# Causal zeroes by GpSimd, wide maxima for batch 0, and a new order of SyncE's loads in an attention stage

### What is the reference?

```python
q, k, v = (_heads(q), _heads(k), _heads(x))
scores = jnp.einsum('bhqd,bhkd->bhqk', q, k) * scale
causal = jnp.tril(jnp.ones((t, t), dtype=bool))
scores = jnp.where(causal, scores, -jnp.inf)
y_ar = jnp.einsum('bhqk,bhkd->bhqd', jax.nn.softmax(scores, axis=-1), v)
e = v[:, :, 1:, :] - y_ar[:, :, :-1, :]
...
ma = jnp.where(jnp.tril(jnp.ones((t - 1, t - 1), dtype=bool)), ma, 0.0)
y_ma = jnp.einsum('bhqk,bhkd->bhqd', ma, e)
```

### Which lines change?

- The mask matmul (`add_k_bf`) is taken out of `scores`. GpSimd instead zeroes the forbidden places of the exponentials in SBUF with `affine_select` (`clear_late`), three instructions per set, over 1, 2 and 1 tiles of 128x512; `answers` also waits for that.
- The ten tiles of a set are put into units in another order, the answers run in the order of keys 0, 3, 2, 1, and the maxima of the next batch are spread over the units as 1, 3, 1, 2, 3.
- From tile 12 on, the maxima of batch 0 are taken two tiles at a time from two-bank buffers (`wide_scores`, `wide_maxima`).
- SyncE issues a set of exponentials before the set of maxima, where both are due. For batch 0, ScalarE issues the first set of exponentials and its row of maxima; the load of the values and its wait are earlier, and the second set's load is later.
- ScalarE's Exp table is readied before `max_t(0)`, and `stay_awake` before the attention has 8 matmuls and not 12.

```diff
@@ -104,8 +104,12 @@
 EXP_PAIRS = [(kt, qt) for kt in range(NT) for qt in range(kt, NT)]
-DIAGONAL = [EXP_PAIRS.index((t, t)) for t in range(NT)]
-LAST_OF_UNIT = [EXP_PAIRS[2 * i + 1][0] for i in range(NPAIR // 2)]
+EXP_UNITS = [((0, 0), (0, 1)), ((0, 2), (0, 3)), ((2, 2), (3, 3)), ((1, 1), (2, 3)), ((1, 2), (1, 3))]
+ANSWER_ORDER = [0, 2, 3, 1]
+READY_AT = [max(i for i, unit in enumerate(EXP_UNITS) for kt, qt in unit if kt == t) for t in range(NT)]
+LAST_OF_UNIT = [max(ANSWER_ORDER.index(kt) for kt, qt in unit) for unit in EXP_UNITS]
+CLEARED_UNITS = [i for i, unit in enumerate(EXP_UNITS) if any(kt == qt for kt, qt in unit)]
+MAX_BESIDE = [(1, 0, 0), (1, 1, 1), (1, 0, 0), (1, 0, 1), (1, 0, 2)]
 NM, NX, NG_X = NS * NPAIR, NS * NPAIR // 2, NPAIR // 2
@@ -120,6 +124,16 @@
+        slot_of = {pair: n for n, pair in enumerate(EXP_PAIRS)}
+
+        def unit_slots(i):
+            a, b = (slot_of[pair] for pair in EXP_UNITS[i])
+            return banks[:, a:b + 1:b - a]
+
+        def diagonal_slots(i):
+            a = [slot_of[pair] for pair in EXP_UNITS[i] if pair[0] == pair[1]]
+            return banks[:, a[0]:a[-1] + 1:max(a[-1] - a[0], 1)]
+
         s = {n: ctx.enter_context(nc.semaphore("s_" + n)) for n in SEMS}
@@ -129,9 +143,11 @@
         pair = [psum(f"pair{i}", [P, 2, 512]) for i in range(2)]
-        accum = [psum(f"accum{i}", [P, 512]) for i in range(2)]
-        turn = [psum(f"turn{i}", [P, 512]) for i in range(2)]
-        max_banks = [turn[1], accum[1]]
+        max_pair = psum("max_pair", [P, 2, 512])
+        max_banks = [max_pair[:, i] for i in range(2)]
+        wide_banks = [pair[0][:], max_pair[:]]
+        accum = [psum("accum0", [P, 512]), max_banks[1]]
+        turn = [psum("turn0", [P, 512]), max_banks[0]]
@@ -436,19 +452,17 @@
             next_max_set(0, 1)
+            hold(sp, s["v_kept"], 16 * B)
+            load_values(0)
             keep_softmax(3)
             keep_features(3)
-            hold(sp, s["ffn_h"], NF * B)
-            for hs in range(2):
-                load_exp_set(0, hs)
-            hold(sp, s["v_kept"], 16 * B)
-            load_values(0)
             for kept in ("q_kept", "k_kept"):
...
             next_max_set(0, 2)
+            hold(sp, s["ffn_h"], NF * B)
+            load_exp_set(0, 1)
             hold(sp, s["max_t_evac"], 1)
-            for hs in range(2):
-                max_row(0, hs)
+            max_row(0, 1)
             next_max_set(0, 3)
@@ -458,14 +472,14 @@
                 for hs in range(NS):
-                    if b + 1 < B:
-                        next_max_set(b + 1, hs)
                     hold(sp, s["st_mm"], NX * b + NG_X * (hs + 1))
...
                         load_exp_set(b + 1, hs + 2 - NS)
+                    if b + 1 < B:
+                        next_max_set(b + 1, hs)
                 if b + 1 < B:
@@ -638,6 +652,14 @@
+            def clear_late(b, hs, j):
+
+                i = CLEARED_UNITS[j]
+                pool.wait_ge(s["exp_done"], NX * b + NG_X * hs + i + 1)
+                weights = diagonal_slots(i).rearrange("p n (h q) -> p n h q", h=HL)
+                pool.affine_select(weights, weights, [[0, weights.shape[1]], [0, HL], [1, P]], ALU.is_ge, 0.0,
+                                   base=0, channel_multiplier=-1).then_inc(s["late_zero"], 1)
+
             def errors(b, hs):
@@ -659,11 +681,17 @@
+                for j in range(len(CLEARED_UNITS)):
+                    clear_late(b, 0, j)
                 if b:
                     rsqrt(norm_first(B + b - 1), (b - 1) % 2)
-                    add_bias(norm_first(B + b - 1), b - 1, 0, s["ffn_base"])
-                for hs in range(NS - 1):
-                    errors(b, hs)
+                for hs in range(1, NS):
+                    clear_late(b, hs, 0)
+                    if b and hs == 1:
+                        add_bias(norm_first(B + b - 1), b - 1, 0, s["ffn_base"])
+                    clear_late(b, hs, 1)
+                    errors(b, hs - 1)
+                    clear_late(b, hs, 2)
                 if b + 1 < B:
@@ -838,6 +866,16 @@
+            def first_exp_set():
+
+                act.wait_ge(s["pad_zero"], 80)
+                act.wait_ge(s["q_kept"], 48)
+                act.wait_ge(s["k_kept"], 48)
+                for hl in range(HL):
+                    act.dma_start(ring[VW * hl:VW * hl + 3 * HD, 0, hl].bitcast(F32),
+                                  head_rows(q_scr, 0, hl, 3 * HD)).then_inc(s["xset0"], 16)
+                act.dma_start(x_sets[:, 0].bitcast(F32), set_rows(k_scr, 0, 0)).then_inc(s["xset0"], 16)
+
             def answers_out(b, hs):
@@ -859,8 +897,8 @@
                         act.wait_ge(s["pv_mm"], STEPS * b + NT * (hs - 1) + LAST_OF_UNIT[i] + 1)
-                    act.activation(banks[:, 2 * i:2 * i + 2], pair[u % 2][:], ACT.Exp, scale=SCALE).then_inc(s["exp_done"], 1)
-                    if hs and i == 0:
+                    act.activation(unit_slots(i), pair[u % 2][:], ACT.Exp, scale=SCALE).then_inc(s["exp_done"], 1)
+                    if hs and i == 1:
                         answers_out(b, hs - 1)
@@ -896,8 +934,11 @@
             keys_in_tokens(B - 1)
+            first_exp_set()
+            ready(ACT.Exp)
             max_t(0)
-            ready(ACT.Exp)
+            act.wait_ge(s["max_t_evac"], 1)
+            act.dma_start(ring[3 * HD:3 * HD + 1, 0].bitcast(F32), mT[0:HL].bitcast(F32)).then_inc(s["xset0"], 16)
             act.wait_ge(s["mq_kept"], 48 * B)
@@ -1124,6 +1165,15 @@
+            def wide_maxima(first, last):
+
+                for m in range(first, last, 2):
+                    hs, i = m // NPAIR, m % NPAIR
+                    dve.wait_ge(s["smax_mm"], m + 2)
+                    dve.tensor_reduce(mpart[:, hs, i:i + 2, :].rearrange("p i h -> p (i h)"),
+                                      wide_banks[m // 2 % 2].rearrange("p i (h k) -> p (i h) k", h=HL),
+                                      AX.X, ALU.max).then_inc(s["smax_red"], 2)
+
             def max_of_tiles(b):
@@ -1179,14 +1229,14 @@
                 if b + 1 < B:
-                    at = [6] + [NPAIR * (hs + 1) + 3 for hs in range(NS - 1)] + [NM]
+                    at = [9] + [NPAIR * (hs + 1) + 3 for hs in range(NS - 1)] + [NM]
                     maxima(b + 1, 0, 1)
...
                         moments(norm_first(B + b - 1), x[b - 1], (b - 1) % 2)
-                    maxima(b + 1, 4, 6)
+                    maxima(b + 1, 4, 9)
                     if b:
@@ -1272,11 +1322,11 @@
                 before_attention(b)
-            maxima(0, 12, 16)
+            wide_maxima(12, 18)
             split(B - 1, 0)
...
             query_features(B - 1)
-            maxima(0, 16, NM)
+            wide_maxima(18, NM)
             max_of_tiles(0)
@@ -1579,6 +1629,21 @@
+            def wide_scores(first, last_m):
+
+                for m in range(first, last_m, 2):
+                    hs = m // NPAIR
+                    if m % NPAIR == 0:
+                        pe.wait_ge(s[f"mset{hs % 2}"], 80 * (hs // 2 + 1))
+                    pe.wait_ge(s["smax_red"], m - 2)
+                    for a in range(2):
+                        qt, kt = MAX_PAIRS[m % NPAIR + a]
+                        dst = wide_banks[m // 2 % 2][:, a]
+                        last = mm(dst, tile(m_sets[:, hs % 2], qt), ring[:, 2 + hs % 2, :, kt * P:(kt + 1) * P], stop=qt != kt)
+                        if qt == kt:
+                            last = mm(dst, ident_bf[:], bc(add_q_bf[:], HL), start=False)
+                    last.then_inc(s["smax_mm"], 2)
+
             def max_turn(b):
@@ -1593,23 +1658,24 @@
                 for a in range(2):
-                    kt, qt = EXP_PAIRS[2 * i + a]
-                    last = mm(pair[u % 2][:, a, :], tile(x_sets[:, hs % 2], kt), ring[:, hs % 2, :, qt * P:(qt + 1) * P],
-                              stop=kt != qt)
-                    if kt == qt:
-                        last = mm(pair[u % 2][:, a, :], ident_bf[:], bc(add_k_bf[:], HL), start=False)
+                    kt, qt = EXP_UNITS[i][a]
+                    last = mm(pair[u % 2][:, a, :], tile(x_sets[:, hs % 2], kt), ring[:, hs % 2, :, qt * P:(qt + 1) * P])
                 last.then_inc(s["st_mm"], 1)
...
                 w = T - P * kt
-                first = EXP_PAIRS.index((kt, kt))
-                pe.wait_ge(s["exp_done"], NX * b + NG_X * hs + (first + NT - kt - 1) // 2 + 1)
+                first = slot_of[kt, kt]
+                pe.wait_ge(s["exp_done"], NX * b + NG_X * hs + READY_AT[kt] + 1)
+                zeroed = next(j for j, i in enumerate(CLEARED_UNITS) if (kt, kt) in EXP_UNITS[i])
+                pe.wait_ge(s["late_zero"], len(CLEARED_UNITS) * (NS * b + hs) + zeroed + 1)
                 if kt == 0 and hs >= 1:
                     pe.wait_ge(s["y_evac"], NS * b + hs)
+                elif kt == 0:
+                    pe.wait_ge(s["v_aug"], b + 1)
                 for hl in range(HL):
```

(27 more changed lines are left out.)

### Where does the old version spend its time?

One profiled execution on the slowest core, in us unless ns is written; L12 is line 12 of the kernel. 1 busy time (PEld: TensorE's weight loads), 2 busy tenths in 40 slices (PEclk: granted clock), 3 DMA queues, 4 the chain that ended last, 5 costly groups with the idle time before them and its releaser, 6 DMA issues.

```text
span 634.9 us, 10436 instructions
## 1 busy us (share of the span) xinstructions
PE 516.4 (81%) x3895; PEld 327.3 (52%) x3895; DVE 343.8 (54%) x926; ACT 213.1 (34%) x298; POOL 206.5 (33%) x244
## 2 busy tenths in 40 slices
PE   1887777899999999998887987894787788788893
PEld 0665333344644564454356763792345566563692
DVE  5654567367566757673034663132488888852131
ACT  1355331454454444545553630220333221110120
POOL 6576553001311122022122257553320212323163
PEclk9998689899999999999999997997999999988998
DMA  8317979732262245225269922322385465111320
GB/s 265 132 34 221 297 221 285 200 98 81 74 170 84 79 98 150 66 54 129 65 131 138 297 86 83 105 75 88 100 231 153 107 190 152 51 35 41 93 61 9
DMA packets 73666, 79.85 MB, mean 126 GB/s; under 512 B 10947, under 2 KB 50500, under 8 KB 73361
## 3 DMA queue, kind: packets, MB, share of 16 engines
q1 hardware_dynamic: 71056, 73.61, 42.0%
q0 software_dynamic: 2560, 5.58, 2.5%
HBM read 44.07 MB, written 35.72 MB: 126 GB/s over the span
## 4 chain that ended last, share of the span: by engine, by line
PE 48%; DVE 15%; DMA 9%; SPq 8%; issue 7%; POOL 6%; ACT 5%; POOLq 0%; DVEq 0%; ACTq 0%
PE ps_accum L1455 21%; PE ps_pair L1455 17%; PE ps_turn L1455 6%; DMA sb_ring<-sb_qs 3%; SPq L356 3%; SPq L350 2%; PE ps_turn L1463 2%; DVE sb_work L1350 2%; POOL sb_rstd L569 2%; DVE sb_stats L1020 2%; DVE sb_mpart L1123 1%; SPq L364 1%; POOL xe_scr L589 1%; DMA sb_expert_rows<-xe_scr 1%; DMA sb_ka_stk<-mk_scr 1%
## 5 line engine op out<-in xcount | busy, mean ns | idle before, releaser
L862 ACT ACTIVATE sb_work<-ps_pair 128x1024 f32<-128x1024 f32 x80 | 80.1, 1026 | 61.1 <-PE ps_pair L1455 60.6
L1455 PE MATMUL ps_pair<-sb_ring,sb_xsets 128*128 128x512 f32 x160 | 63.7, 474 | 9.9 <-DMA sb_ring<-sb_qs 6.0
L1123 DVE TENSOR_REDUCE sb_mpart<-ps_turn 128x4 f32<-128x512 f32 x80 | 55.0, 687 | 27.5 <-PE ps_turn L1455 27.3
L1123 DVE TENSOR_REDUCE sb_mpart<-ps_accum 128x4 f32<-128x512 f32 x80 | 55.0, 688 | 22.4 <-PE ps_accum L1455 21.7
L1455 PE MATMUL ps_pair<-sb_ident_bf,sb_ones_bf 128*128 128x512 bf16 x189 | 50.1, 421 | 12.3 <-DMA sb_x<-y_scr 8.0
L1455 PE MATMUL ps_accum<-sb_work,sb_v_aug 128*32 128x128 f32 (+3 forms) x768 | 53.9, 392 | 0.3 <-ACT sb_work L862 0.3
L650 POOL TENSOR_TENSOR sb_e_pad<-sb_v_next,sb_y_ar 128x128 f32<-128x128 f32 x16 | 7.4, 461 | 125.2 <-DVE sb_y_ar L1167 118.5
L1455 PE MATMUL ps_turn<-sb_ring,sb_m_sets 128*128 128x512 f32 x80 | 39.3, 492 | 9.7 <-DVE sb_mpart L1123 8.6
L1455 PE MATMUL ps_accum<-sb_ring,sb_m_sets 128*128 128x512 f32 x80 | 41.3, 516 | 4.3 <-DVE sb_mpart L1123 3.8
L1455 PEld LDWEIGHTS ps_pair<-sb_ring,sb_xsets 128*128 128x128 f32 x160 | 30.3, 196 | 21.6 <-issue 8.1
L1350 DVE TENSOR_TENSOR sb_work<-ps_pair,sb_cst 128x1024 f32<-128x1024 f32 x32 | 37.5, 1213 | 2.2 <-PE ps_pair L1455 2.1
(11 more groups left out here) (253 smaller groups left out, 1037.5 us busy)
## 6 DMA issues: line engine op xcount, KB each, us to landing
sb_expert_rows<-xe_scr SPq DMA_DIRECT2D x16, 258.0 KB, 2.8
sb_m_sets<-q_scr SPq DMA_DIRECT2D x16, 256.0 KB
sb_xsets<-k_scr SPq DMA_DIRECT2D x16, 256.0 KB
sb_ka_stk<-mk_scr SPq DMA_DIRECT2D x4, 1024.0 KB
xe_scr<-sb_cst SPq DMA_DIRECT2D x4, 1024.0 KB, 13.1
sb_mw<-in_mw SPq DMA_DIRECT2D x16, 256.0 KB, 5.8
sb_ka_stk<-mk_scr SPq DMA_DIRECT2D x8, 512.0 KB
q_scr<-sb_qs SPq DMA_DIRECT2D x12, 256.0 KB, 3.4
```

What stands on the lines that cost most here:

```text
L862: act.activation(banks[:, 2 * i:2 * i + 2], pair[u % 2][:], ACT.Exp, scale=SCALE).then_inc(s["exp_done"], 1)
L1123: dve.tensor_reduce(mpart[:, m // NPAIR, m % NPAIR, :], max_banks[m % 2][:].rearrange("p (h k) -> p h k", h=HL), AX.X, ALU.max).then_inc(s ...
L1455: return pe.matmul(dst, lhsT, rhs, start=start, stop=stop, skip_group_check=True)
```

### How fast was the old version?

| what | us |
|---|---|
| median of 3 runs | 637.1 (635.43 to 637.25) |
| the profiled execution's own time | 636.67 |
| its span | 634.9 |
| busy in the span: PE / PEld | 516.4 (81%) / 327.3 (52%) |
| busy: DVE | 343.8 (54%) |
| busy: ACT | 213.1 (34%) |
| busy: POOL | 206.5 (33%) |
| chain that ended last, by engine | PE 48%, DVE 15%, DMA 9%, SPq 8%, issue 7%, POOL 6%, ACT 5% |

### What did the forecast say?

The prediction took TensorE to bound the attention. Its terms, 10.6 (masks) + 2.5 (batch 3) + 3 (start) + 2 (remaining waits), sum to 18.1 us saved, so about 619 us, with a range of 611 to 629.

### What happened to the run time?

New time over old: 0.9729, so faster.

The changed kernel takes 620.9 us (median of 4 runs, 620.27 to 621.86), for 637.17 us of the kernel before in the same session. The ratio is 0.9729, with a 95% interval of 0.9687 to 0.977: faster by 2.7%, 16.3 us by the medians. The forecast was 619 us, with a range of 611 to 629.

What follows compares the result with a forecast made beforehand.

Steps and rivals of the forecast that it cites:

- TensorE bounds the attention: In batch 1's stage TensorE is busy for 55.68 of 60 us, so what shortens its queue there shortens the stage.
- A mask costs 0.22 us on the path: Attention scores: removing 16 mask matmuls per batch saves 3.5 us per batch, 10.6 us for batches 0 to 2.
- The remaining waits: TensorE's waits for rows of maxima behind a maxima set's issue, which now comes after: 2 us gained.
- The start comes 3 us earlier: Ahead of batch 0, with the first set on ScalarE and shorter maxima, the start should come 3 us earlier.
- Batch 3 is partly SyncE's: In batch 3 part of the time is SyncE's, 4.66 us at one load, which faster TensorE does not shorten; gain 2.5 us.
- GpSimd's clearing mostly hides: Clearing exponentials adds some 10 us per batch on GpSimd, with 49 us free; it mostly hides, exponentials running a unit ahead.
- The way in which the forecast would have failed: Each two-tile clearing stops TensorE over 1.1 us in all 16 sets; with other clearings' waits the gain is gone: 639 us.

### Why was the prediction right in total, and where its steps missed?

The main cause of the 16.3 us is a shorter set of heads in the attention, together with an order of SyncE's loads that lets it be shorter. Of the 15.7 us by which the span got shorter, 9.1 lie in batches 1 and 2. Another 4.1 us, by the medians, are the earlier start as far as it was kept. Three parts act in the attention, and they lean on each other. With the causal masks put back on TensorE the kernel took 628.8 us, 7.9 more. With only SyncE's order of sets put back it took 631.5 us, 10.6 more. Yet that order alone, put into the kernel before, brought 0.65% (4.2 us of 642, interval 0.34 to 0.96%), and the regrouping of units, answers and maxima alone 0.54% (3.5 us, 0.26 to 0.81%). Batch 1 shows how they stack: 59.36 us before; 58.06 with the order; 56.77 with order and regrouping; 54.63 with the masks gone as well. Regrouped and without masks, but with the old order, it stays at 56.91 us. Under the old order the masks bring batch 2 only 0.8 us (58.43 to 57.66), under the new one 2.2. The masks taken out of the kernel before alone were not tried.

Point by point:

- **TensorE bounds the attention, and what shortens its queue shortens the stage.** Right in the main. In batch 1 its idle time was 4.3 us before and is 2.5 after, so it is still the bound. The exception is a stretch in the second set of batch 1, where 2.3 us of VectorE (a normalisation between two maxima) stand in the chain once the masks are gone.
- **A mask costs 0.22 us on the path, 3.5 us per batch, 10.6 in batches 0 to 2.** This is the step that was mis-sized. Taken out, 16 masks brought 2.1 to 2.2 us per batch in batches 1 and 2. A middle set of batch 1 took 10.41 us with its four masks and 9.74 without, 0.17 us a mask; the four masks of the first set brought 0.58 us, 0.15 each, and those of the second 0.21, 0.05 each. The 0.22 us was the length of a piece of the chain, and it was multiplied by all masks as if VectorE would follow everywhere. The pieces did get 0.22 to 0.24 us shorter, but other pieces of a middle set got 0.25 us longer, most of it where TensorE's matmuls for the maxima follow VectorE closely, and in the second set VectorE's own work came into the chain. Batch 0 took 2.0 us less without the masks than with them put back, and batch 3 0.9 less. The Trainium skill, TensorE: Matmul & The Clock Gate, section "Wait — 56ns, not 53.3ns?", has 215.7 ns from start to start for 512 columns at the full clock; an estimate by it is 3.45 us for 16 masks. The trace agrees for a mask in the stream (0.22 to 0.24 us in a piece of the chain), but what the stage gave back is the 2.1 us measured.
- **Nothing was forecast for the regrouping.** It was worth 1.3 us per batch in batches 1 and 2 under the new order, 0.5 under the old. That made up for the 1.3 to 1.4 us per batch that the masks lacked there, so the sum came out near by errors that cancel: luck, and not a sum with the right terms.
- **The remaining waits, behind a maxima set's issue: 2 us.** Too small, and the wrong kind of number. The rows were misread besides: of the 6.0 us, 2.4 were the wait ahead of batch 0 (the 3.2 us was the transfer, during part of which TensorE still worked), and 2.2 stood in batch 3, behind no maxima set at all, so 1.5 us were left. Above all, the waits of the kernel before were measured at its own pace. With sets of 9.7 us and not 11, the old order, put back into the changed kernel, made TensorE wait 17.5 us for rows of maxima, where it waited 6.0 in the kernel before and waits 6.8 with the new order. The order of loads is worth 10.3 to 10.6 us to the changed kernel and some 4 us to the old one.
- **The start comes 3 us earlier.** It came 7.9 us earlier, but about half of that was not kept. With everything ahead of the attention put back the kernel took 625.0 us, so the start is worth 4.1 us. The largest loss is in batch 0, which took 58.59 us for 55.00 with the late start. The third set's load stands in SyncE's queue behind 2.0 MB of the state's loads and one of the values. With the late start SyncE issued the first of these just as the first scores came, and with the change 3.7 us after them, so that TensorE stood for 3.4 us at 126.76 us: its start had moved further than SyncE's queue. Moving the values' load out of the way changed nothing (621.2 us): then the first transfer of the set's own was held up at its issue, for 7.85 us. How much of the earlier start is the wide maxima and how much the moved loads was not tried apart.
- **Batch 3 is partly SyncE's, and gets 2.5 us.** It got 1.25. SyncE's issue of the four transfers of its third set took 5.9 us before and 5.7 after, and TensorE waited 3.1 us for 2.2. As forecast, a faster TensorE did not shorten that; the wait grew, and at the lower clock after it part of the gain went.
- **GpSimd's clearing mostly hides.** Right. The 48 clearings take 37.7 us, of which 1.1 us shows as a wait of TensorE's answers, once, in batch 3, where no maxima fill the queue. The way in which the forecast would have failed, a stop of 1.1 us in each of 16 sets, did not come: the exponentials run far enough ahead.
- **Not in the forecast: 2.2 us lost behind the attention**, where the work is the same. In one stretch of about 40 us there, TensorE's granted clock was 0.83, for 0.91 before. No run tested why. Six variants of the kernel had 0.4 to 3.1 us more than before in that part, so it moves with no single part of the change; and one and the same kernel spreads as far, as executions of the kernel before took 635.8 us at a mean granted clock of 0.969 and 644.8 us at 0.942. It may be chance of the executions that were traced.

### What carries over to other kernels?

When an engine's queue gets shorter, do not add up the waits that the old trace shows behind a transfer: work out when the transfer is issued, and ask what the wait will be at the new pace. A load that an in-order issuing engine places behind another one, with a wait of its own, sets the shortest period that the stage can have. And do not multiply a saved instruction by the length of its piece in the old chain: here the pieces got shorter by all of it, 0.22 us, but the 16 masks of a batch brought 0.13 us each, as another engine followed so closely that it took part of it back, and in one of four sets nearly all.

### What did the runs show of the hardware?

- The issue of one transfer by SyncE, usually 0.4 us, took 7.87 us for the values right behind the 2.0 MB of loads of the attention's state. Whichever load came next was the one held up: with the values moved behind it, the first transfer of the third set took 7.85 us, and its four together 9.07 where they take 1.5 elsewhere. The Trainium skill, DMA: Bandwidth & Descriptors, section "Queues, rings and completion order", says that SyncE and ScalarE each have a row of rings of their own over the same 16 engines, and that an engine takes the entries of a ring in order. The trace agrees with the first half: the 5 transfers and the row that ScalarE now issues are a queue of their own in the page of the profile, with 296 packets. Whether the third set would come earlier on ScalarE's queue was not tried.
- After waits of 3.1 to 3.4 us TensorE ran slower. From 289 to 296 us of the span, right behind the wait for batch 3's third set, the granted clock was 0.57, and a pair of score matmuls took 1.22 us where it takes 0.74 at full clock:

```profile
285.97 0.43 PE L1505 MATMUL ps_accum<-sb_work,sb_v_aug 128*32 128x128 f32 x8
289.54 1.22 PE L1505 MATMUL ps_pair<-sb_ring,sb_xsets 128*128 128x512 f32 x2 [3.14 <-POOL sb_work L660]
290.70 1.08 PE L1505 MATMUL ps_accum<-sb_work,sb_v_aug 128*32 128x256 f32 x8
```

  The kernel before waited 2.17 us at the same place, with a granted clock of 1.00 after it. So a wait that grows by 1 us can cost more than that 1 us. The length of the wait does not settle it, though: with only the new order of loads in the kernel before, TensorE waited 1.84 us there, and the clock of the 7 us behind it was 0.76. Of the two levels, 1.2 and 2.4 GHz, a mean of 0.57 means that most of this stretch ran at the lower one.
- A short wait of TensorE was read better from its weight loads than from its matmuls, whose ends are modelled: 1.3 us of waiting in the former row of batch 1 and 0.7 in the latter, where taking the cause away brought 1.3 us; in batch 2 it was 0.9 and 0.2, and brought 0.9. It is no rule for all cases: with the old order in the changed kernel, the rows of batch 1 have 2.7 and 2.2 us, and the new order brought 2.3.
